# Inverting the blocks of a delta rule: 16 by 16 on VectorE, the rest by merges, and 16 filter taps on TensorE

## The chip, the cores and the metric

The kernel runs on the 8 cores of one Trainium2 chip. Each core takes one of 4 sequences and one half of its 1024 positions: 512 positions of its own, behind a prefix of 512. The metric is the device time in microseconds of the slowest core. Its engines are TensorE (PE), VectorE (DVE), ScalarE (ACT), GpSimd (POOL), and SyncE (SP), which issues most transfers.

## The reference

A decoder of two layers on (4, 1024, 256) in fp32: delta rule attention, cross attention, feed-forward, bank attention, cross attention, tiled feed-forward. Only the first part matters here. Its chunked delta rule inverts, for each head and each chunk of 32 positions, a unit lower triangular matrix, and its values pass two causal depthwise filters:

```python
q, k = l2norm(q), l2norm(k); v = v * beta; kb = k * beta
T = where(tri_strict, -(kb @ k.T), 0)          # per chunk
for i in range(1, c):
    T[i, :i] += T[i, :] @ T[:, :i]
T = T + eye(c)                                 # inverse of I + strict(kb k^T)
u, w = T @ v, T @ kb
for chunk: u_i = u - w @ S; o = q @ S + tril(q @ k.T) @ u_i; S += k.T @ u_i
# branches: 7 taps (local_w) and 25 taps (mid_w), per channel, over v
```

## The kernel before

The kernel works with chunks of 128, not 32, which gives the same outputs. There are 4 tiles of 128 positions in the prefix and 4 of its own, each with 4 heads of 64 channels. All is in the second block of `delta_attention` (L608 on); a block is a barrier between all engines, and each engine runs its own queue in the order written, with semaphores between them. The first block (L357) has projected, filtered and activated q, k, v.

The order in the block is this. PE turns q, k and v to rows (L618, L630). ACT copies them out of PSUM and squares q and k, DVE sums the squares and makes factors (L1063), k and q are scaled (on DVE for the prefix, on POOL L991 for the own half) and turned back (L640). PE makes the gram matrices -k k^T (L654), ACT copies them as KU (L859).

T is then built from the identity. `start_T` (L1075) puts the entries next to the diagonal in place. Each level n of `LEVELS` (L71, sizes 2 to 64, six levels) joins two blocks of size s to one of 2s, for each half and in two pairs of tiles j. POOL gathers the second halves of KU (`take_KU`, L984), ACT those of T (`take_T`, L855); PE multiplies (`products`, L684) and turns T (`turn_T`, L671); ACT copies both (`take_P`, `take_U`, L864, L879); PE multiplies again (`corrections`, L693), and DVE puts the result into T with a predicated copy (`grow`, L1085), or, for sizes 32 and 64, ACT with block copies (`grow_blocks`, L871). All six levels of the prefix (L773) come first, with the turns and gram products of the own half among them, then the six own levels (L789), with the prefix values and the S steps (`less_wS`, `take_u`, `state`, `next_S`: PE, ACT, PE, DVE) among them. With the last level done follow the own values and four steps with outputs (L808), branch turns and features.

The 64 filter taps, 32 for each of two channel halves, are DVE instructions of 128 x 512 (`conv`, L1044). Their number before each merge is written out by hand (L1110 to L1141). `br_r` is raised by the last one; PE's turns of the branches (L752) and SP's loads of the feed-forward weights (L611) wait for it. DVE's two sums over v (L1150) and the S steps of the own half follow in its queue.

## Time and profile before

| | us |
|---|---|
| median of 3 runs | 500.2 (496.76 to 513.34) |
| profiled execution | 493.56 |
| its span on the slowest core (core 0) | 491.8 |
| spans of the other cores | 488.2 to 490.6 |
| first PE instruction of the recurrence's block | 44.93 |
| PE busy, whole span | 406.6 (83%) |
| DVE busy | 315.7 (64%) |
| ACT busy | 237.7 (48%) |
| POOL busy | 64.1 (13%) |

The busy shares are means over many stages. Only the stretch from 45 to 171 us belongs to the block described here, and it has to be read from timelines. PEclk is the clock granted to TensorE as a share of 2.4 GHz. In a timeline, a line merges instructions of one kind; the number in brackets is the idle time of the engine before it, and who ended it.

### The profile page before, as it was taken

The numbers are of one execution on the slowest core, as the hardware profiler recorded it, in microseconds if no ns is written. First come the engines' busy times: TensorE is split into PE (matmuls) and PEld (weight loads), VectorE is DVE, ScalarE is ACT, GpSimd is POOL, SyncE is SP. The second block draws the span as 40 slices with busy tenths as digits, with TensorE's granted clock in tenths as the row PEclk, the third lists the DMA queues.
The fourth block names the chain that finished last, engine by engine and source line by source line (L and its number), as shares of the span: only waits on it lengthen the run. The fifth ranks groups of instructions, "written<-read, shape, count | busy, mean of one in ns | idle before, by whom it ended". The sixth has DMA issues, their size and how long they took to land.

```text
span 491.8 us, 7187 instructions; the slowest of 8 cores (488.2 to 491.8 us)
## 1 busy us (share of the span) xinstructions
PE 406.6 (83%) x2391; PEld 325.0 (66%) x2393; DVE 315.7 (64%) x823; ACT 237.7 (48%) x651; POOL 64.1 (13%) x74
## 2 busy tenths in 40 slices
PE   2994789999989799978799788899999986995850
PEld 1463678889987458864678257588888875874520
DVE  0586696788975957454857997638511435477567
ACT  1566778784864242235577645122222574880200
POOL 8000256231207500001001100000000000001000
PEclk9987999999999955978899999999999998899585
DMA  7530000000022055632000041400000000000001
GB/s 177 157 136 3 0 1 2 2 1 1 2 75 98 0 143 125 162 114 82 1 1 2 0 173 32 140 0 2 1 1 0 1 0 1 2 0 1 0 1 43
DMA packets 22950, 20.71 MB, mean 42 GB/s; under 512 B 10635, under 2 KB 21400, under 8 KB 22400
## 3 DMA queue, kind: packets, MB, share of 16 engines
q1 hardware_dynamic: 22784, 20.23, 13.6%
q0 software_dynamic: 128, 0.02, 0.3%
q8 instruction: 19, 0.31, 0.3%
q14 instruction: 19, 0.16, 0.1%
HBM read 19.68 MB, written 0.56 MB: 41 GB/s over the span
## 4 chain that ended last, share of the span: by engine, by line
PE 33%; DVE 13%; ACT 7%; issue 3%; ACTq 0%; DVEq 0%
PE PS L2034 6%; PE PS L2041 6%; PE PS L1562 5%; PE PS L1544 3%; ACT sc L1572 2%; PE PS L2122 2%; PE PS L1998 2%; PE PS L2499 2%; PE PS L2114 1%; PE PS L295 1%; DVE sc L1608 1%; PE PS L1675 1%; PE PS L1553 1%; PE PS L1837 1%; PE PS L2012 1%
## 5 line engine op out<-in xcount | busy, mean ns | idle before, releaser
L1054 DVE SCALAR_TENSOR_TENSOR branch<-ywq,midw,branch 128x512 f32<-128x512 f32 x48 | 36.0, 815 | 0.1
L2034 PE MATMUL PS<-bias,bk 128*128 128x256 f32 x128 | 32.8, 381 | 1.5 <-ACT bias L301 1.5
L2041 PE MATMUL PS<-bv,xvw 128*128 128x256 f32 x128 | 32.5, 379 | 0.0
L2075 ACT ACTIVATE xvw<-PS 128x256 f32<-128x256 f32 x32 | 12.3, 384 | 40.8 <-PE PS L2034 40.7
L989 POOL COPY kT<-KU 128x512 f32<-128x512 f32 x24 | 19.6, 819 | 82.6 <-ACT KU L862 44.6
L1572 ACT ACTIVATE sc<-PS,minus_max,rq 128x78 f32<-128x78 f32 x64 | 25.7, 433 | 5.4 <-DVE minus_max L1601 5.3
L2034 PEld LDWEIGHTS PS<-bias,bk 128*128 128x128 f32 x128 | 24.0, 190 | 5.1 <-ACT bias L301 2.0
L2041 PEld LDWEIGHTS PS<-bv,xvw 128*128 128x128 f32 x128 | 24.3, 190 | 3.4
L2391 POOL TENSOR_TENSOR resid<-xa,bet 128x512 f32<-128x512 f32 x2 | 2.5, 1270 | 176.2 <-DVE xa L253 176.2
L1562 PE MATMUL PS<-xvw,pT 128*128 128x256 f32 x80 | 20.5, 411 | 0.2 <-ACT pT L1580 0.2
L1562 PE MATMUL PS<-O,pT 128*128 128x256 f32 x80 | 19.8, 401 | 0.2 <-ACT pT L1580 0.2
L1562 PEld LDWEIGHTS PS<-xvw,pT 128*128 128x128 f32 x80 | 15.9, 206 | 3.5 <-issue 1.2
L1562 PEld LDWEIGHTS PS<-O,pT 128*128 128x128 f32 x80 | 16.0, 205 | 2.6 <-issue 0.4
L478 DVE SCALAR_TENSOR_TENSOR acckv<-rawkv,convw,acckv 128x512 f32<-128x512 f32 x24 | 16.1, 746 | 2.2 <-ACT acckv L445 2.1
L689 PE MATMUL PS<-T_pre,kT 128*128 128x128 f32 x96 | 13.2, 280 | 4.7 <-POOL kT L989 2.1
L2122 PE MATMUL PS<-xT,ywq 128*128 128x256 f32 x64 | 15.3, 387 | 1.5 <-ACT xT L301 1.5
L301 ACT ACTIVATE xT<-PS 128x512 f32<-128x512 f32 x8 | 4.8, 597 | 23.4 <-PE PS L295 23.4
L1553 PE MATMUL PS<-ident,sc 128*128 128x128 f32 x80 | 11.6, 287 | 4.8 <-DVE sc L1608 4.7
L1572 ACT ACTIVATE sc<-sc,minus_max 128x77 f32<-128x77 f32 x32 | 11.0, 348 | 9.4 <-DVE minus_max L1594 9.3
L674 PE MATMUL PS<-ident,qT 128*128 128x128 f32 x96 | 14.6, 275 | 1.0 <-ACT qT L857 1.0
L689 PEld LDWEIGHTS PS<-T_pre,kT 128*128 128x128 f32 x96 | 11.7, 191 | 5.7 <-POOL kT L989 3.8
L1580 ACT ACTIVATE pT<-PS 128x512 f32<-128x512 f32 (+1 forms) x24 | 11.2, 526 | 8.6 <-PE PS L1553 8.5
(450 smaller groups left out, 1050.4 us busy)
## 6 DMA issues: line engine op xcount, KB each, us to landing
bk<-in_L_xattn_Wkv SPq DMA_DIRECT2D x1, 2048.0 KB
bv<-in_L_attn_k SPq DMA_DIRECT2D x1, 2048.0 KB, 11.3
bk<-in_L_attn_kT SPq DMA_DIRECT2D x1, 2048.0 KB, 8.2
bv<-in_L_attn_v SPq DMA_DIRECT2D x1, 2048.0 KB, 9.8
bias<-biasrow SPq DMA_DIRECT2D x16, 77.0 KB, 2.8
ywq<-in_L_ffn_w1T SPq DMA_DIRECT2D x1, 1024.0 KB, 6.0
ywo<-in_L_ffn_w2T SPq DMA_DIRECT2D x1, 1024.0 KB, 8.7
ywq<-in_L_xattn_Wq SPq DMA_DIRECT2D x1, 1024.0 KB, 6.2
```

What stands on the lines that cost most here:

```text
L478: do(dve.scalar_tensor_tensor(acc_of(o, own), raw_of(o, own, k), convw[:, o, k:k + 1], acc_of(o, own), ALU.mult, ALU.add), convd if k == K ...
L674: m = pe.transpose(PS[:, NB * own + 2 * j, q * P:(q + 1) * P], Tsec[:, j, q * P:(q + 1) * P], ident[:, :])
L689: m = pe.matmul(PS[:, NB * own + 2 * j + 1, q * P:(q + 1) * P].rearrange("p (h n s) -> p h n s", h=2, s=s), KUsec[:, j, q * P:(q + 1) * P] ...
L989: do(pool.tensor_copy(KUsec[:, j, :].rearrange("p (h n s) -> p h n s", h=2 * H, s=LEVELS[n + 1]), seconds_of(all_heads(KU, own, j), LEVELS ...
L1054: do(dve.scalar_tensor_tensor(dst, v, by, dst, ALU.mult, ALU.add), br_r if job == len(taps) - 1 else None, lag=1)
L1544: m = pe.matmul(PS[:, bank, first * KP:(first + 2) * KP], lhs, rhs, start=True, stop=True)
L1553: m = pe.transpose(PS[:, 4 + n, k % 4 * P:(k % 4 + 1) * P], sc[:, b % 2, :, :].rearrange("p h m -> p (h m)")[:, k * P:(k + 1) * P], ident[ ...
L1562: m = pe.matmul(PS[:, 7, 0:D], pT[:, k, :], self.valued[:, k, :], start=k == 0, stop=k == KC - 1)
L1572: do(act.activation(sc[:, b % 2, s, 0:self.keys], src, ACT.Exp, bias=nm[:, b % 2, s:s + 1], scale=1.0 if self.rq is None else self.rq[:, b ...
L2034: m = pe.matmul(PS[:, 4 + k % 2, 0:W], bk[:, c, n * P:(n + 1) * P], xsT[:, c, half * W:(half + 1) * W], start=c == 0, stop=c == ND - 1)
L2041: m = pe.matmul(PS[:, 6 * half + i, 0:D], gl[:, k % 3, i * P:(i + 1) * P], bv[:, n, :], start=n == 0, stop=n == BC - 1)
L2122: m = pe.matmul(PS[:, base + 1 + j % 3, o % 2 * W:(o % 2 + 1) * W], ywq[:, c, o * P:(o + 1) * P], xT[:, c, half * W:(half + 1) * W], start ...
```

## The change

T is no longer built up from the identity through sizes 1 to 8. ACT copies, from the gram matrices in PSUM, the diagonal blocks of 32 to a scratch tile (`blocks_out`, four copies of 32 partitions). DVE (`solve`) transposes it in blocks of 32, so that each partition holds whole blocks of 16 by 16, inverts these along the free axis by doubling (2, 4, 8: product, sum, product, sum), transposes back, and DVE and ACT place the results on the diagonal of T (`placed`, `place`). Levels 16, 32 and 64 remain as they were, the first by `grow` on DVE, the others by `grow_blocks` on ACT.

16 of the 25 wide taps of channel half 0 become PE products with diagonal matrices, which POOL makes in the first block (in T_own's memory) and which are summed in one PSUM bank; ACT copies the sum to `branch`. The other 48 taps stay on DVE in another order. `midw`, needed early, moves from SP's loads to those of POOL's queue. T_pre and T_own begin as zeros. q and k get separate turns, sums and factors; the own k is scaled on DVE, the negated own k is made by POOL. The first own products wait for both masks of q k (`am`), as before; the prefix's S steps move behind the own levels, and the feed-forward loads also wait for `t0`. The diff, cut to this:

```diff
-LEVELS = [1, 2, 4, 8, 16, 32, 64]
+LEVELS = [16, 32, 64]
+BLK = 16
+QD = 32
+PE_TAPS = 16
...
+        conv_loads += [(midw[:, :, :], chunks(A["L0_attn_mid_w"]))]
...
-                            for m in (T_pre, T_own):
-                                do(pool.tensor_copy(m[:, :, :].rearrange("p t (h n) -> p (t h) n", h=H), rows(ident[:, :], NB * H)), lag=1)
+                            do(pool.memset(T_pre[:, :, :], 0.0), lag=1)
+                            pool.wait_ge(conv_in, 16 * len(conv_loads))
+                            for k in range(PE_TAPS):
+                                do(pool.tensor_scalar(tapw[:, k, :], ident[:, :], midw[:, 0, k:k + 1], None, ALU.mult), lag=1)
...
+                mid1 = [(1, 1, k, KM, midw) for k in range(KM)]
+                others = [(0, c, k, KL, localw) for k in range(KL) for c in range(ND)] + [(1, 0, k, KM, midw) for k in range(PE_TAPS, KM)]
+                taps = [t for two in itertools.zip_longest(mid1, others) for t in two if t]
+                first_of_PE = taps.index((1, 0, PE_TAPS, KM, midw))
...
+                        sp.wait_ge(t0, 8)
...
+                        def mid_taps(ks):
+                            for k in ks:
+                                m = pe.matmul(PS[:, TAP_BANK, :], tapw[:, k, :], window(0, k, KM), start=k == 0, stop=k == PE_TAPS - 1)
...
 
-                        turn_qk(0)
+                        turn_k(0)
+                        turn_k(1)
+                        mid_taps(range(0, 2))
+                        turn_back_k(0)
+                        mid_taps(range(2, 4))
+                        products_of(0, False, gp)
+                        turn_q()
+                        mid_taps(range(4, 10))
                         turn_v(0)
-                        turn_qk(1)
-                        turn_back(0)
-                        products_of(0, False, gp, range(NJ))
+                        mid_taps(range(10, PE_TAPS))
+                        turn_v(1)
                         for n in range(NL):
                             for j in range(NJ):
                                 products(0, n, j)
                                 turn_T(0, n, j)
+                            if n == 0:
+                                turn_back_k(1)
                             if n == 1:
-                                turn_v(1)
-                            if n == 2:
-                                turn_back(1)
-                            if n == 3:
-                                products_of(1, False, gp, range(NJ))
-                            if n > 3:
-                                products_of(1, True, kqm, (n - 4,))
+                                turn_back_q()
                             for j in range(NJ):
                                 corrections(0, n, j)
-                        pe.wait_ge(am, NJ)
+                            if n == 1:
+                                products_of(1, False, gp)
+                        products_of(1, True, kqm)
+                        turn_all(0)
 
                         for n in range(NL):
                             for j in range(NJ):
                                 products(1, n, j)
                                 turn_T(1, n, j)
-                            if n == 0:
-                                turn_all(0)
                             if n == 1:
                                 values(0)
-                            if n > 2:
-                                less_wS(n - 2)
+                            if n == 2:
+                                state(0)
                             for j in range(NJ):
                                 corrections(1, n, j)
-                            if n > 1:
-                                state(n - 2)
+                        less_wS(1)
                         turn_all(1)
+                        state(1)
                         values(1)
+                        less_wS(2)
+                        state(2)
                         start_u(NB)
+                        less_wS(3)
+                        state(3)
                         start_u(NB + 1)
...
+                        def blocks_out(own):
+                            act.wait_ge(gp, of_pair(own, NJ - 1))
+                            if own:
+                                act.wait_ge(sqr, 3 * NJ)
+                            for q in range(P // QD):
+                                r = slice(QD * q, QD * q + QD)
+                                dst = scratch_of(own)[r, 0:QD * BLK].rearrange("p (c u i) -> p i u c", u=2, i=NB * H)
+                                src = PS[r, NB * own:NB * own + NB, :].rearrange("p b (g n) -> p (b g) n", n=P)[:, :, QD * q:QD * q + QD].rearrange("p i (u c) -> p i u c", u=2)
+                                do(act.activation(dst, src, ACT.Copy), ex_r, lag=1)
+
+                        def place(own):
+                            act.wait_ge(zt_r, own + 1)
+                            if own:
+                                act.wait_ge(tz, 1)
+                            for q in range(2):
+                                for u_ in range(2):
+                                    do(act.activation(placed(own, q, u_), solved(own, q, u_), ACT.Copy, scale=halves[QD * q:QD * q + QD, u_:u_ + 1]), t0, lag=1)
...
+                        for own in range(2):
+                            for j in range(NJ):
+                                take_k(own, j)
+                        take_back_k(0)
+                        blocks_out(0)
                         for j in range(NJ):
                             take_kk(0, j)
+                        for j in range(NJ):
+                            take_q(j)
+                        for j in range(NJ):
+                            take_v(0, j)
+                        place(0)
+                        take_taps()
...
+                            if n == 0:
+                                for j in range(NJ):
+                                    take_v(1, j)
+                            if n == 2:
+                                blocks_out(1)
...
+                        for j in range(NJ):
+                            take_kk(1, j)
+                        take_all(0)
+                        place(1)
...
+                        pool.wait_ge(tp_p, 1)
+                        do(pool.memset(T_own[:, :, :], 0.0), tz, lag=1)
                         take_KU(0, 1)
                         normalise(0)
+                        normalise(1)
+                        minus_own(0)
+                        minus_own(1)
                         take_KU(0, 2)
-                        normalise(1)
-                        take_KU(0, 3)
                         scale_v(0)
-                        take_KU(0, 4)
+                        take_KU(1, 0)
                         scale_v(1)
-                        take_KU(0, 5)
-                        for n in range(NL):
-                            take_KU(1, n)
+                        take_KU(1, 1)
+                        take_KU(1, 2)
...
+                        def solve(own):
+                            flat = scratch_of(own)
+                            Y, O, N, T, tmp, X_ = flat[:, 0:512], flat[:, 512:1024], flat[:, 1024:1280], flat[:, 1280:1536], flat[:, 1536:2048], flat[:, 512:576]
+                            dve.wait_ge(ex_r, 4 * (own + 1))
+                            do(dve.transpose(O, Y))
+                            by_row = O.rearrange("p (c u r) -> p c u r", u=2, r=BLK)
+                            Nv = N.rearrange("p (c r) -> p c r", r=BLK)
+                            do(dve.tensor_scalar(Nv, by_row[:, :, 0, :], halves[:, 0:1], None, ALU.mult))
+                            do(dve.scalar_tensor_tensor(Nv, by_row[:, :, 1, :], halves[:, 1:2], Nv, ALU.mult, ALU.add))
+                            do(dve.tensor_copy(tile_of(T, 1, (2 * (BLK + 1), BLK // 2)), tile_of(N, 1, (2 * (BLK + 1), BLK // 2))))
+                            for s in (2, 4, 8):
+                                n, step = BLK // (2 * s), 2 * s * (BLK + 1)
+                                for p in range(n) if s < 8 else (0,):
+                                    at, cube = p * step, [s, s, s]
+                                    prod = tmp[:, p * s ** 3:(p + 1) * s ** 3].rearrange("p (c a k) -> p c a k", c=s, a=s)
+                                    do(dve.tensor_tensor(prod, tile_of(N, at + s, (0, s), (1, s), (BLK, s)), tile_of(T, at, (BLK, s), (0, s), (1, s)), ALU.mult), lag=0 if p == n - 1 else n - 1)
+                                do(dve.tensor_reduce(X_[:, 0:n * s * s], tmp[:, 0:n * s ** 3].rearrange("p (x k) -> p x k", k=s), X, ALU.add))
+                                for p in range(n):
+                                    at = p * step
+                                    prod = tmp[:, p * s ** 3:(p + 1) * s ** 3].rearrange("p (c a k) -> p c a k", c=s, a=s)
+                                    do(dve.tensor_tensor(prod, tile_of(T, at + s * (BLK + 1), (0, s), (1, s), (BLK, s)), tile_of(X_, p * s * s, (s, s), (0, s), (1, s)), ALU.mult), lag=0 if p == n - 1 else n - 1)
+                                do(dve.tensor_reduce(tile_of(T, s, (step, n), (BLK, s), (1, s)), tmp[:, 0:n * s ** 3].rearrange("p (n c a k) -> p n c a k", n=n, c=s, a=s), X, ALU.add))
+                            do(dve.transpose(flat[:, 0:512], tile_of(T, 0, (BLK, BLK), (0, 2), (1, BLK))), zt_r)
+                            if own:
+                                dve.wait_ge(tz, 1)
+                            for q in range(2, 4):
+                                for u_ in range(2):
+                                    do(dve.tensor_scalar(placed(own, q, u_), solved(own, q, u_), halves[QD * q:QD * q + QD, u_:u_ + 1], None, ALU.mult), t0d, lag=1)
 
...
+                        scale_k(0)
+                        unit_blocks(0)
                         for j in range(NJ):
-                            dve.wait_ge(tcp, j + 1)
-                            do(dve.tensor_tensor(two_tiles(kt[:, duo(0, j), :]), two_tiles(kt[:, duo(0, j), :]),
-                                                 bc(ss[:, 0, 1, 2 * j * H:2 * (j + 1) * H].rearrange("p (t h) -> p t h", t=2), DH), ALU.mult), nrm, lag=1)
+                            sum_squares(1, j)
                         for j in range(NJ):
                             minus_back(j)
+                        factors(1)
                         dve.wait_ge(delta_in, 16 * (len(delta_loads) + len(router_loads)))
+                        solve(0)
+                        scale_k(1)
                         for j in range(NJ):
-                            start_T(0, j)
+                            sum_squares(2, j)
+                        factors(2)
+                        do(dve.tensor_scalar(stat_of(2, 1), stat_of(2, 1), 1.0, None, ALU.mult), kf_r)
+                        unit_blocks(1)
+                        conv(2)
                         for n in range(NL):
-                            if n == 0:
-                                sum_squares(1, 0)
-                                conv(2)
-                            if n == 1:
-                                sum_squares(1, 1)
-                                factors(1)
-                                conv(1)
-                            if n == 2:
-                                conv(5)
-                            if n == 3:
-                                conv(2)
-                                start_T(1, 0)
-                                conv(1)
-                            if n == 4:
-                                start_T(1, 1)
-                                conv(5)
-                            if n == 5:
-                                mask_kq(0)
-                                conv(3)
-                                mask_kq(1)
                             if n < ND_L:
                                 for j in range(NJ):
                                     grow(0, n, j)
+                            elif n == 1:
+                                conv(6)
+                            else:
+                                solve(1)
+                                mask_kq(0)
+                                mask_kq(1)
                         for n in range(NL):
-                            conv(7 if n == 0 else 10 if n == 1 else 5 if n < ND_L else 7)
+                            conv((4, 7, 7)[n])
                             if n < ND_L:
                                 for j in range(NJ):
                                     grow(1, n, j)
-                            if n > 1:
-                                next_S(n - 2)
+                        next_S(0)
+                        conv(4)
+                        next_S(1)
+                        conv(4)
+                        next_S(2)
+                        conv(3)
+                        next_S(3)
                         conv(len(taps))
```

## Rows read from the trace of the kernel before

**Rows 1.** Span of core 0.

```profile
core 0: 491.8 us, clock 0.908
```

**Rows 2.** Busy by stage: PE, PEld, DVE, ACT, POOL, PEclk, DMA share, GB/s.

```profile
56.00:97.00 41.00, 36.11 (x325) 33.49 (x326) 31.77 (x51) 33.28 (x71) 20.47 (x26) 1.00 0.01 2
...
97.00:140.00 43.00, 40.92 (x366) 39.24 (x366) 39.65 (x58) 31.63 (x69) 8.82 (x10) 1.00 0.01 2
```

**Rows 3.** Timeline of DVE, own half: start us, us, instruction.

```profile
103.72 2.46 DVE L1089 COPY_PREDICATED T_own<-pairs,PS 128x512 f32<-128x512 int32 x2 [1.42 <-PE PS L698]
...
105.98 7.39 DVE L1054 SCALAR_TENSOR_TENSOR branch<-ywq,midw,branch 128x512 f32<-128x512 f32 x10
...
120.25 1.43 DVE L1089 COPY_PREDICATED T_own<-pairs,PS 128x512 f32<-128x512 int32 x2
...
142.31 1.21 DVE L1145 TENSOR_REDUCE sm<-O 128x16 f32<-128x1024 f32 x1
```

**Rows 4.** Timeline of PE: transposes, a level, prefix values, 512 columns.

```profile
17.77 3.60 PE L389 MATMUL PS<-xpT,wqkv 128*128 128x512 f32 x8
...
77.34 1.13 PE L689 MATMUL PS<-T_pre,kT 128*128 128x128 f32 x8
...
97.37 1.08 PE L689 MATMUL PS<-T_own,kT 128*128 128x128 f32 x8
...
109.90 3.79 PE L720 MATMUL PS<-vb,U 128*128 128x64 f32 x32
...
121.14 1.08 PE L689 MATMUL PS<-T_own,kT 128*128 128x128 f32 x8
...
122.06 0.60 PE L674 MATMUL PS<-ident,qT 128*128 128x128 f32 x4
...
124.27 1.99 PE L698 MATMUL PS<-O,U 128*128 128x128 f32 x16
```

**Rows 5.** Timeline of ACT: gram copies, copies of P.

```profile
54.68 2.06 ACT L862 ACTIVATE KU<-PS 128x512 f32<-128x512 f32 x4 [1.40 <-PE PS L667]
...
58.54 0.77 ACT L868 ACTIVATE W_pre<-PS 64x256 f32<-64x256 f32 x2
```

**Rows 6.** Timeline of DVE: small and middling instructions.

```profile
31.80 0.19 DVE L112 SCALAR_TENSOR_TENSOR ss<-ss 128x32 f32<-128x32 f32 x1
31.90 0.18 DVE L113 SCALAR_TENSOR_TENSOR ss<-ss 128x32 f32<-128x32 f32 x1
...
46.68 0.69 DVE L1060 TENSOR_REDUCE ss<-ywo 128x8 f32<-128x512 f32 x1 [2.79 <-ACT ywo L837]
...
50.14 1.29 DVE L1103 TENSOR_TENSOR kt<-kt,ss 128x512 f32<-128x512 f32 x2
...
55.40 2.47 DVE L1078 COPY_PREDICATED T_pre<-pairs,PS 128x256 f32<-128x256 int32 x4 [1.60 <-ACT KU L862]
...
182.69 0.41 DVE L1425 TENSOR_SCALAR wo<-wo,mixw,onormw 128x256 f32<-128x256 f32 x1
...
202.84 0.43 DVE L1472 COPY msb<-ms 128x512 f32<-128x512 f32 x1
```

**Rows 7.** Busy and clock in stretches of 4 us, columns as in rows 2.

```profile
48.00:52.00 4.00, 4.00 (x27) 3.62 (x25) 3.12 (x12) 2.97 (x7) 0.00 (x0) 0.77 0.00 0
...
68.00:72.00 4.00, 1.91 (x17) 1.72 (x16) 3.83 (x6) 1.67 (x4) 4.00 (x5) 1.00 0.00 0
...
212.00:216.00 4.00, 0.66 (x3) 0.69 (x4) 3.18 (x14) 2.77 (x5) 0.18 (x1) 0.71 0.00 0
```

**Rows 8.** Timeline of DVE: S updates and the block's end.

```profile
148.08 0.60 DVE L1096 TENSOR_TENSOR S<-S,PS 64x128 f32<-64x128 f32 x2 [3.44 <-PE PS L736]
...
150.78 0.69 DVE L1145 TENSOR_REDUCE sm<-O 128x8 f32<-128x512 f32 x1 [2.10 <-ACT O L905]
...
158.40 0.60 DVE L1096 TENSOR_TENSOR S<-S,PS 64x128 f32<-64x128 f32 x2 [1.76 <-PE PS L736]
...
170.43 0.20 DVE L1187 TENSOR_SCALAR F<-s_ 128x64 f32<-128x64 f32 x1
```

279 lines of the change are left out of this document (163 added, 116 removed).

## The prediction

> **What bounds the kernel now.** I read the spans of all cores first (all eight agree, so core 0 stands for them [rows 1]), then busy time by stage, then the timelines of VectorE (DVE), TensorE (PE), ScalarE (ACT) and GpSimd (POOL) across the recurrence, 45 to 171 us. The rest of the span is untouched code behind a block boundary: what the recurrence's block gains or loses, the kernel does. Two stretches differ [rows 2]. From 56 to 97 us (prefix half) PE is busy 36.1 and ACT 33.3 of 41 us, DVE 31.8: a ring PE, ACT, PE, DVE per level. From 97 to 140 us (own half) DVE is busy 39.65 of 43: there DVE sets the pace, since convolution taps stand in its queue ahead of each merge. Ten taps take 7.39 us, 0.74 each, and the merge for which PE has long finished comes behind them [rows 3]. The taps end at 142.3 [rows 3]; then comes the serial chain of S updates, to 170.6 us [rows 8].
>
> **What goes.** (a) Four of six levels below 16, in each half, are replaced by a solver; a level of 16 joins 32 and 64: three of six levels go per half. One level costs PE two product groups, two turns and the corrections: 2 x 1.08 (0.9 start to start) + 2 x 0.45 + 2.0 = 4.7 us, so 6 levels are 28 us of PE [rows 4]. On ACT each loses two copies for P and one for U per pair, 2 x (0.77 + 0.50) [rows 5], and the take of T. POOL loses half its 24 gathers, all off the path. (b) DVE loses the start copies (8 of about 0.65, from 4 in 2.6) and 12 of 16 merges (four of these at 1.23, the others at 0.72 [rows 3, 6]): 5.2 + 10.7 = 16 us. (c) 16 of 64 taps go to PE: 16 x 0.74 = 11.8 us off DVE. Sum off DVE: about 28 us.
>
> **What comes.** (d) The solver on DVE, once per half, 25 dependent or nearly dependent instructions. An independent small one follows at 0.10 us, a dependent one after its 0.19 and a 0.04 gap [rows 6]. Two transposes of 512: no row shows one; from above it is bounded by the merge of runs of two, 1.23 us [rows 3], from below by a plain copy of 512, 0.43 [rows 6]. I take 0.69, that of a product or reduction of 512, as it streams as many elements: 2 x 0.73. Splitting halves: two of 256 elements, 2 x 0.45 = 0.90. A copy of 8: 0.21. Size 2: two groups of four small products, 2 x 0.51, two reductions, 2 x 0.22 = 1.46. Size 4: 1.30. Size 8: two products of 512 and two reductions of 512, 4 x 0.73 = 2.92 [rows 6]. Sum 8.25. Then four placements of 256 elements at 0.36: 1.5. Their inner stride is 16 or 32 elements; if that counts as the runs of two do, the products, transposes and placements cost 1.2 to 1.3 and 0.7 instead, 3.6 us more per half. I take the low value, since the doubling was seen on predicated copies alone, and keep 9.75 + 3.6 = 13.35 for the range. (e) Further DVE work: sums of squares and factors in three kinds instead of two, the own k scaled on DVE (1.29) and not on POOL, two memsets: about 5 us. DVE in all: +2 x 9.75 + 5 - 28 = -3.5 us. So nearly no load goes; what can win is order: a shorter ring, and taps out of the way of merges.
>
> The Trainium skill, VectorE: DVE Perf Modes, section on the errata of SBUF-source instructions, says that each instruction pays a fixed latency, so many small ones pay it many times. That speaks against (d). Its fp32 form, (N+151)/0.96 ns, gives as an estimate 0.69 us at 512 and 0.17 at 8, and by it, with no overlap of the small ones, a solver of about 8.9 us; rows 6 show 0.69 and 0.17 to 0.19, so the trace agrees, and the sum goes by the rows.
>
> (f) 16 tap products on PE: a fp32 product is two records, 8 records of 512 columns take 3.60 us, so 0.90 a tap and 14.4 us in all [rows 4]. They lie in PE's wait for the first solver. (g) ACT: blocks out, 4 copies in 2.06 as for the kk copies [rows 5], their replacement per half 4 placements of 256 elements, 1.5. They write with an inner stride that no ACT row has; 0 from below, and 2.06 again, as if doubled, from above. (h) In the first block POOL makes 16 diagonal tiles, and midw joins the loads that ACT, DVE and PE wait for. POOL is idle there otherwise and the two initial copies go; if midw lands late, ACT's first take waits: 0 to 2 us, I take 0. The load of the FFN weights now also waits for the own placements, long before the last tap; nothing.
>
> **The new schedule, from the same start.** Up to the products of the prefix nothing moves: the first gram product reaches ACT at 54.7 before [rows 5], the second a microsecond later. Two taps stand ahead of the turn back; PE's clock rises near 49.8 (0.5 for 1.84 us of the window 48 to 52 [rows 7]), and they end at 50.9 when k is scaled at 50.8 [rows 6]; two more end at 53.8, products at 55.9. Blocks out to 58.1. Solver to 66.4, placed at 68.0. Behind it stand PE's last taps: 12 x 0.9 plus transposes from 55.9 end at 68.6, the copy of the taps on ACT at 69.3, the last v turn at 69.9. So solver 0 has 1.9 us of cover, and level 16 starts at 69.9 (before: 77.3 [rows 4]).
> Level 16: products and turns 2.7, turn back 0.9, corrections 2.0, merge: 76.3. POOL, which now zeroes T_own only behind the last PE tap, then gathers, scales q and negates the own k; by its idle time it keeps ahead of PE. Level 32 with the q turns: corrections end 81.1. Only then do PE's own gram products come, 81.1 to 83.1. DVE, with 8 taps done, has waited since 80.8. ACT's blocks out end at 85.3: a new stall of 4.5 us that takes away part of the gain. Solver 1 to 93.6, placed 95.1, two masks of kq (1.3 each) 97.7, and the first own products wait for the masks. Behind that wait in PE's queue stand all own levels, the prefix values and every S step. Before, own level 2 began at 97.4 and own level 16 at 121.1 [rows 4]; now own level 16 begins at 97.7: 23.4 us earlier.
>
> **Clock.** PE has little between 85.8 and 94.6 (6 of 9 us) and nothing from 94.6 to 97.7. Before, in 212 to 216, with PE busy 0.66 of 4 us, the clock had fallen to a mean of 0.71, and in 48 to 52, after the block's start at 44.9, it came back only about 5 us after work began [rows 7]. I take it as fallen (1.2 GHz): one own level's products and turns, 2.7 at 2.4 GHz, take 5.4: +2.6 (the last turn is warm). The Trainium skill, TensorE: Matmul & The Clock Gate, What's actually happening, holds the slow clock to be the default state and activity what releases it; by it the first own level runs slow, and the sum keeps 2.6 us, which stand in it from rows 7 in any case.
> Own level 16 then ends at 105.8. DVE's 7 + 7 taps end at 116.2, values of the prefix (2.0 + 3.8 on PE) push the corrections of 32 to 115.1, level 64 ends at 121.4. The T turn, u, state and S steps of the prefix are now behind it: S of tile 3 is ready at 132.0, and DVE waits in it for some 6 us, more than before, as PE to ACT to PE to DVE handoffs stand there in series. The last 11 taps: 8.2, 140.2. Two sums, 2.4: 142.6. First own S 143.2, before 148.7 [rows 8]: -5.5. In the tail the turns of the branches are early, so DVE's 2.1 us of waiting at 150.8 and 0.3 behind it go: -2.4 more. The rest (158.4 to 170.6) is a continuous DVE run and stays [rows 8]. Sum: **-7.9 us**.
>
> **Rivals.**
> (1) Forecast, -8: 0.47. Its own range is -11 to -4 (solver placements and ACT's strides 0 to 4 worse, block one 0 to 2 worse, the cold clock worth 0 to 2.6).
> (2) The clock stays up in both pauses and the two transposes cost as a copy: -7.9 - 2.6 - 0.5 on solver 1 and 1 on later handoffs = about -12. For: with PE busy 1.91 of 4 us in 68 to 72 it stayed at 1.00 [rows 7]. Against: the new lull is longer. 0.23.
> (3) Little change: DVE's strided products and transposes at the double price. Solver 1 adds 3.6, solver 0 adds 3.6 - 1.9 = 1.7, and the now longer pause of PE in solver 0 costs another 2.5 in clock: -7.9 + 7.8 = about 0. 0.18.
> (4) Slower: the solver itself becomes the bound. Its place is DVE, with PE, ACT and all later taps behind it; solver 0 counts above 1.9 us, solver 1 in full. It decides against the change from (7.9 + 1.9) / 2 = 4.9 us more per half, so at 13.1 us against 8.25; slower by 2% (+10) from 9.9 more, at 18 us. That needs all 25 instructions at twice their rows; against that stands every small row here. 0.12.
> That the change does not do what it says (levels gone, but the chain set by taps) is within (3): DVE's load falls by 3.5 only.
>
> **Numbers.** The profiled execution took 493.56 us for a span of 491.8; the three runs shown have a median of 500.2, 1.3% higher. The sum gives 483.9 of span, 485.7 for that execution, and 492 against the median. Two per cent, about what a measurement of this kernel can tell, is 10 us. Case 2 and a quarter of case 1 pass it: faster 0.36. Slower by over 2%: most of case 4, 0.10. Within: 0.54. The range reaches from case 2 with the spread of the runs (483) to case 3 and a little beyond (502).
>
> **What would show it.** Right: a DVE group of transposes near 0.7 us and a solver near 8 us, twice; PE's taps ahead of 69 us; own level 16 starting near 98 us; a DVE wait of 4 to 5 us for ACT's blocks ahead of solver 1; PEclk below 1 behind it; last tap near 140; the block ending near 163. Wrong: solvers over 10 us; a chain that waits on POOL (own minus k, gathers of KU); the clock low in the prefix levels; or a last tap after 145 us.

## The result: slower, not faster

The changed kernel took 504.41 us (median of 4 runs, 504.2 to 505.94), the kernel before 498.48 beside it; the ratio is 1.016, 95% interval 1.013 to 1.019. The forecast was 492 in 483 to 502. By the bound of 2% this is no change, but the sign is clear and the time lies outside the range. In some executions the cores of a die run at a lower clock; the ratios leave such executions out (504.35 us stand against 496.3 in this one), and the block numbers of e1 below are of the four cores, 0, 1, 6 and 7, that show none of it. The profiled execution spans 502.5 us against 491.8 [rows 1].

Below, core 7 of the changed kernel stands against core 0 of before. "The block" runs from VectorE's first sum of squares to its MEMSET of ones; its numbers are medians over eight cores, counted from that start. It took 124.3 us before and 130.2 after, 6.0 more where 7.9 less were forecast.

The first lines of the page of the changed kernel:

```profile
span 502.5 us, 6728 instructions; the slowest of 8 cores (497.0 to 502.5 us)
PE 406.4 (81%) x2185; PEld 316.6 (63%) x2185; DVE 313.8 (62%) x862; ACT 228.8 (46%) x618; POOL 65.5 (13%) x79
```

Only GpSimd's busy time grew, by 1.4 us. TensorE's did not fall either, though half its levels are gone: it has the taps now, and its mean granted clock is 0.875 instead of 0.908. The loss is waiting, and work slowed behind the waits, so only the timelines show it. VectorE's, from the first solver to the masks of q k ahead of own level 16 (start, length, line, operation, and in brackets the wait before it):

```profile
60.61 0.71 DVE L1207 STREAM_TRANSPOSE U<-U 128x512 f32<-128x512 f32 x1 [4.70 <-ACT U L937]
...
65.97 1.02 DVE L1218 TENSOR_TENSOR U<-U 128x512 f32<-128x512 f32 x1
...
69.52 0.71 DVE L1225 STREAM_TRANSPOSE U<-U 128x512 f32<-128x512 f32 x1
70.27 1.90 DVE L1230 TENSOR_SCALAR T_pre<-U,halves 32x256 f32<-32x256 f32 x4
...
94.73 0.71 DVE L1207 STREAM_TRANSPOSE ywo<-ywo 128x512 f32<-128x512 f32 x1 [5.61 <-ACT ywo L937]
...
103.76 2.65 DVE L1230 TENSOR_SCALAR T_own<-ywo,halves 32x256 f32<-32x256 f32 x4
106.45 2.48 DVE L1235 TENSOR_TENSOR aT<-PS,maskI 128x512 f32<-128x512 f32 x4
```

Both solvers wait for ScalarE's block copies, 4.70 and 5.61 us. The solvers last 9.6 (60.61 to 70.23) and 9.0 us. ScalarE's timeline shows why the waits are long, and what stands behind the copies:

```profile
56.26 4.22 ACT L937 ACTIVATE U<-PS 32x512 f32<-32x512 f32 x4 [3.12 <-PE PS L730]
60.50 2.07 ACT L953 ACTIVATE KU<-PS 128x512 f32<-128x512 f32 x4
...
70.33 2.72 ACT L945 ACTIVATE T_pre<-U,halves 32x256 f32<-32x256 f32 x4 [4.82 <-DVE U L1225]
...
90.42 4.21 ACT L937 ACTIVATE ywo<-PS 32x512 f32<-32x512 f32 x4
...
100.18 2.06 ACT L953 ACTIVATE KU<-PS 128x512 f32<-128x512 f32 x4
104.24 2.07 ACT L977 ACTIVATE U<-PS 128x512 f32<-128x512 f32 x4 [1.99 <-PE PS L744]
106.16 2.72 ACT L945 ACTIVATE T_own<-ywo,halves 32x256 f32<-32x256 f32 x4
```

The four block copies take 4.22 us, the four KU copies of as many elements per partition 2.07; one alone lasts 1.04 us against 0.60. And TensorE:

```profile
73.73 1.11 PE L687 MATMUL PS<-ident,ywq 128*128 128x128 f32 x4 [4.36 <-ACT branch L927]
74.63 1.91 PE L754 MATMUL PS<-T_pre,kT 128*128 128x128 f32 x8
...
96.10 3.36 PE L763 MATMUL PS<-W_pre,U 128*128 128x128 f32 x16 [3.13 <-ACT U L972]
...
109.08 1.13 PE L754 MATMUL PS<-T_own,kT 128*128 128x128 f32 x8 [3.63 <-DVE aT L1235]
...
110.64 1.91 PE L754 MATMUL PS<-T_own,kT 128*128 128x128 f32 x8
...
151.06 1.83 PE L821 MATMUL PS<-ident,branch 128*128 128x128 f32 x8 [4.14 <-DVE branch L1167]
```

These are its four waits of over 3 us, and behind each the same work takes longer, at own level 16 from the second group of products on: 1.91 us for eight records that took 1.08 before [rows 4]. The windows of that core give the granted clock (the column behind the five engines):

```profile
72.00:76.00 4.00, 2.27 (x11) 2.28 (x12) 3.76 (x12) 3.77 (x7) 0.00 (x0) 0.59 0.00 0
96.00:100.00 4.00, 3.36 (x16) 3.07 (x16) 3.65 (x19) 2.32 (x6) 0.00 (x0) 0.58 0.00 0
108.00:112.00 4.00, 2.92 (x19) 2.96 (x20) 3.93 (x6) 3.39 (x7) 1.05 (x1) 0.79 0.00 0
152.00:156.00 4.00, 2.85 (x15) 2.48 (x13) 3.91 (x7) 2.35 (x5) 3.04 (x4) 0.50 0.91 250
```

A mean of 0.50 is its lower level, 1.2 GHz. From 76 to 80 us it was 0.55. So the clock was down behind every one of the four waits, in the prefix levels 16 and 64 and in the tail too, where the sum had it at full speed.

### The profile page after: what moved, and what is told of

It reads as the page before. It is cut to its first block, busy times and chain, and to the rows that moved or that the text cites. A ratio compares the mean times of both kernels' runs of the same rounds, so it can differ in the third digit from the quotient of the medians.

```text
span 502.5 us, 6728 instructions; the slowest of 8 cores (497.0 to 502.5 us)
## 1 busy us (share of the span) xinstructions
PE 406.4 (81%) x2185; PEld 316.6 (63%) x2185; DVE 313.8 (62%) x862; ACT 228.8 (46%) x618; POOL 65.5 (13%) x79
## 4 chain that ended last, share of the span: by engine, by line
PE 32%; DVE 15%; ACT 6%; issue 3%; ACTq 0%; DVEq 0%
PE PS L2184 6%; PE PS L2191 6%; PE PS L1712 4%; PE PS L1694 3%; PE PS L2272 2%; ACT sc L1722 2%; PE PS L2649 2%; DVE sc L1758 1%; PE PS L2264 1%; PE PS L301 1%; PE PS L1825 1%; PE PS L1703 1%; PE PS L1987 1%; PE PS L2637 1%; PE PS L2162 1%
## 5 line engine op out<-in xcount | busy, mean ns | idle before, releaser
L2184 PE MATMUL PS<-bias,bk 128*128 128x256 f32 x128 | 34.2, 394 | 1.5 <-ACT bias L307 1.5
L2191 PE MATMUL PS<-bv,xvw 128*128 128x256 f32 x128 | 34.4, 396 | 0.0
L2191 PEld LDWEIGHTS PS<-bv,xvw 128*128 128x128 f32 x128 | 25.4, 199 | 3.8
L1167 DVE SCALAR_TENSOR_TENSOR branch<-ywq,midw,branch 128x512 f32<-128x512 f32 x33 | 24.5, 781 | 0.2
L1090 POOL COPY kT<-KU 128x512 f32<-128x512 f32 x12 | 9.3, 786 | 68.1 <-ACT KU L953 50.4
L1694 PE MATMUL PS<-O,hidden 128*128 128x160 f32 x64 | 15.0, 406 | 3.1 <-ACT spare L1725 2.3
L1712 PEld LDWEIGHTS PS<-O,pT 128*128 128x128 f32 x80 | 15.4, 197 | 2.3 <-issue 0.4
L2234 DVE TENSOR_TENSOR xb<-xa,PS 128x512 f32<-128x512 f32 x2 | 1.4, 688 | 24.4 <-PE PS L2191 24.4
L1694 PEld LDWEIGHTS PS<-O,hidden 128*128 128x128 f32 x64 | 13.4, 270 | 3.9 <-ACT spare L1725 2.9
## 6 DMA issues: line engine op xcount, KB each, us to landing
bv<-in_L_attn_v SPq DMA_DIRECT2D x1, 2048.0 KB, 11.4
```

The costliest lines, as they stand in the source:

```text
L1167: do(dve.scalar_tensor_tensor(dst, v, by, dst, ALU.mult, ALU.add), br_r if job == len(taps) - 1 else None, lag=0 if same else 1)
L1694: m = pe.matmul(PS[:, bank, first * KP:(first + 2) * KP], lhs, rhs, start=True, stop=True)
L1712: m = pe.matmul(PS[:, 7, 0:D], pT[:, k, :], self.valued[:, k, :], start=k == 0, stop=k == KC - 1)
L2184: m = pe.matmul(PS[:, 4 + k % 2, 0:W], bk[:, c, n * P:(n + 1) * P], xsT[:, c, half * W:(half + 1) * W], start=c == 0, stop=c == ND - 1)
L2191: m = pe.matmul(PS[:, 6 * half + i, 0:D], gl[:, k % 3, i * P:(i + 1) * P], bv[:, n, :], start=n == 0, stop=n == BC - 1)
```

## The experiments

In the table, "own 16" is the start of own level 16 on TensorE, "last tap" the end of VectorE's last tap, "behind" the time from the block's end to VectorE's second group of BATCH_NORM_AGGREGATE, near 260 us; all in us, medians over the cores, and the ratio is against the kernel before on the same chip.

| kernel | own 16 | last tap | block | behind | ratio (95%) |
|---|---|---|---|---|---|
| before | 50.4 (own level 2) | 95.5 | 124.3 | 88.5 | 1 |
| changed | 62.6 | 104.7 | 130.2 | 89.2 | 1.016 (1.013 to 1.019) |
| changed, again | 62.6 | 105.2 | 130.9 | 89.1 | 1.017 (1.012 to 1.021) |
| e1 copies' loops | 57.8 | 100.0 | 126.0 | 89.2 | 1.008 (1.006 to 1.010) |
| e2b and half on VectorE | 56.6 | 98.8 | 125.3 | 87.0 | 1.007 (1.005 to 1.009) |
| e3 warm | 61.3 | 101.8 | 125.4 | 88.1 | 1.006 (1.002 to 1.009) |
| e4 early taps | 62.6 | 101.0 | 126.2 | 86.8 | 1.002 (0.998 to 1.007) |
| e5 all taps on VectorE | 63.4 | 118.8 | 145.6 | 86.8 | 1.043 (1.041 to 1.045) |
| e7 e1, e3, e4 together | 57.9 | 94.4 | 121.1 | 90.6 | 0.998 (0.996 to 1.000) |
| e9 before, 48 taps | - | 89.4 | 123.6 | 89.6 | 0.999 (0.996 to 1.001) |
| e10 short solver | 57.4 | 100.5 | 126.1 | 89.2 | 1.012 (1.009 to 1.015) |
| e13 placements first | 62.1 | 104.0 | 129.5 | 89.2 | 1.011 (1.007 to 1.014) |
| e14 e10 and e13 | 54.3 | 95.8 | 122.2 | 87.0 | 0.993 (0.990 to 0.996) |
| e12 changed, tail | 62.5 | 104.6 | 129.7 | 85.7 | none |
| e16 before, tail | 50.4 (own level 2) | 95.4 | 123.0 | 85.9 | 0.990 (0.986 to 0.994) |
| e8 e7 and tail | 57.7 | 94.4 | 116.6 | 85.2 | 0.981 (0.978 to 0.984) |
| e15 e8, placements first | 57.4 | 95.6 | 117.8 | 83.9 | 0.981 (0.977 to 0.985) |

**The changed kernel again**, beside e2b, e5 and e7, with no edit.

> The changed kernel as it stands, on the chip of the runs beside it, so that they can be compared with it. All theories: 1.6% slower than before, block of the recurrence about 130 us against 124.3.

It repeated itself within 0.7 us of block. Steps of that size in the block (e2b against e1, e9, e12, e13) can't be told from none; the others are larger.

**e1: are ScalarE's block copies slow by their order?** The scratch is written in the order of the PSUM read, 32 floats apart. The two loops are exchanged, so that PSUM is read with the stride and SBUF written in a row:

```diff
-dst = scratch_of(own)[r, 0:QD * BLK].rearrange("p (c u i) -> p i u c", u=2, i=NB * H)
+dst = scratch_of(own)[r, 0:QD * BLK].rearrange("p (c u i) -> p c u i", u=2, i=NB * H)
...
-.rearrange("p i (u c) -> p i u c", u=2)
+.rearrange("p i (u c) -> p c u i", u=2)
```

> The changed kernel, with the two loops of each of ACT's four block copies exchanged: the scratch is written in contiguous runs of 16 matrices, and PSUM is read with a stride of 128 elements instead. Theory A (a write with a stride of 32 elements is what doubles the copy): four copies take 2.1 us instead of 4.2, solver 0 and solver 1 start 2.1 us earlier each, own level 16 starts about 4 us earlier, the kernel is 4 us faster than the changed one. Rival B (any stride costs, on either side): 4.2 us stay, no change in time. Rival C (the chain is set elsewhere, by the late taps): copies are shorter, the time is not.

ScalarE's timeline of e1, core 7:

```profile
54.86 2.42 ACT L937 ACTIVATE U<-PS 32x512 f32<-32x512 f32 x4 [3.12 <-PE PS L730]
```

Four copies in 2.42 us instead of 4.22: the strided write cost 1.8 us in each half, the strided read nothing that shows (one copy lasts 0.59 us, a KU copy 0.60). Own level 16 came 4.8 us earlier and the block ended 4.2 us earlier, more than twice 1.8; what gave the rest was not taken apart. At own level 16 this is the largest step of the single edits that leave the output whole. In the block e1, e3 and e4 gain 4.2, 4.9 and 4.0 us, which does not rank them.

**e2b: and half of them on VectorE.** Of the four copies, two go to VectorE, in the order of e1.

```diff
-for q in range(P // QD):
+for q in range(2):
...
+for q in range(2, 4):
...
+    do(dve.tensor_copy(dst, src), ex_d, lag=3 - q)
```

> The changed kernel with ACT's block copies in exchanged loop order, and two of each four moved to DVE, which waits there anyway; ACT's copies of KU wait for DVE's. The copies then take about 1.2 us on each engine instead of 4.2 in a row. If the serial chain sets the end: 3 us less per half, 5 to 6 us less in all than the changed kernel, 1.5 us less than the exchanged order alone. If DVE's copies from PSUM cost more with a stride (1 us each and up): 3.5 to 4.5 in all.

1.2 us more at own level 16, 0.7 in the block. The expectation had 1.5 more than e1; what is left of the copies is worth little.

**e3: what does the clock cost?** Products of 512 columns whose result nobody reads stand in three pauses of TensorE: ahead of the last v turn (5), behind the turn of T (4), ahead of the turns of the branches (5).

```diff
+for _ in range(n):
+    pe.matmul(PS[:, to, :], ident[:, :], xT[:, 0, :], start=True, stop=True)
```

> The changed kernel, with idle TensorE time filled by products that nobody reads (extra work, output unchanged): 5 of 512 columns while PE waits for the tap copy and T_pre, 4 ahead of the first own product, 5 ahead of the first branch turn. Theory: the granted clock stays at 1.0 behind the three pauses; prefix level 16 shortens by about 2.3 us, own level 16 by about 1.5, the tail behind the last tap by about 2.4, in all 4 to 6 us faster than the changed one. Rival: the clock is not on the path (ACT and DVE set the steps), under 1 us.

Own level 16 came 1.3 us earlier (59.6 to 62.0 over the cores). From there to the last prefix S (96.6 us in the changed kernel, 93.7 here) it gained 1.5 more (own first level warm; my sum had priced it at 2.6), from that S to the block's end 1.9. The block is 4.9 us shorter: the clock is a second cause. What it costs ahead of own level 16 is not settled: the pause in prefix level 64 was left open, and on core 7 the clock there was 0.50 from 92 to 100 us, where the products of q k took 3.73 us, against 2.14 at the full clock.

**e4: taps into VectorE's wait.** Twelve instead of six taps ahead of the second solver.

```diff
-conv(6)
+conv(12)
```

> The changed kernel, with 12 taps instead of 6 in DVE's wait ahead of solver 1 (5.6 us idle there), so that 5 instead of 11 are left behind the last prefix S step. If the last tap sets the end, the last tap comes 4.4 us earlier and the kernel gains 3 to 4.5 us. If POOL's work beside it makes each tap 1.1 us, the six end 1 us after ACT's blocks and solver 1 starts about 1 us later; gain then 2.5 to 3.5. If the chain of T and S sets the end alone: no gain or 1 us slower.

Own level 16 did not move, the last tap came 3.7 us earlier and the block ended 4.0 earlier: six taps now lie in the wait of 5.6 us for ScalarE. In the changed kernel it matters where the taps stand.

**e5: what is the move of 16 taps worth here?** All 64 on VectorE, none on TensorE.

```diff
-[(1, 0, k, KM, midw) for k in range(PE_TAPS, KM)]
+[(1, 0, k, KM, midw) for k in range(KM)]
```

> The changed kernel with one part undone: all 64 taps on DVE, none on TensorE, no diagonal tiles; the other order is kept, so 27 taps instead of 11 stand behind the last prefix S step. If the taps off DVE are what the change lives on, the last tap comes about 11.8 us later and the kernel is 10 to 12 us slower than the changed one. If they cost as much as they give (POOL, clock, the wait for their copy), within 3 us of it: level 16 of the prefix can start at 73 instead of 74.6, but TensorE idles from 63 and runs its first levels slow.

VectorE's timeline, core 7:

```profile
145.57 19.73 DVE L1157 SCALAR_TENSOR_TENSOR branch<-ywq,midw,branch 128x512 f32<-128x512 f32 x27
```

27 taps stand in one run behind the last prefix S, and the block is 15.4 us longer, more than the 16 x 0.74 = 11.8 us of the taps. The run takes 12.2 us more than that of 11 taps (7.50 us), and the last prefix S comes 1.9 us later (98.5 for 96.6). All sixteen taps lie behind the S steps here; in other places, in VectorE's waits, they may cost less, which was not tried.

**e9: and in the kernel before?** Sixteen taps left out of it (its output lacks them), fewer between the merges.

```diff
+[(1, 0, k, KM, midw) for k in range(KM) if not 1 <= k <= 16]
...
-conv(7 if n == 0 else 10 if n == 1 else 5 if n < ND_L else 7)
+conv((4, 7, 4, 4, 5, 5)[n])
```

> The kernel before with 16 of its 64 taps left out (output is not the reference's), in the new order of the taps, and with 4, 7, 4, 4, 5 and 5 of them between the own merges instead of 7, 10, 5, 5, 5 and 7: what the taking of 16 taps from VectorE is worth by itself, at no price on TensorE. By the prediction's reading (VectorE is the bound from 97 to 142 us) the last tap comes 11.8 us earlier and the block about as much less the serial S chain's part, 6 to 10 us shorter: ratio 0.98 to 0.988. If the ring of TensorE, ScalarE and VectorE is nearly as long as the taps, the last tap gains under 6 us and the ratio is 0.99 or above.

Ratio 0.999: nothing to measure, against 0.98 to 0.988 by my reading. VectorE of e9, core 0, the first own merge and the first own S:

```profile
102.91 2.45 DVE L1091 COPY_PREDICATED T_own<-pairs,PS 128x512 f32<-128x512 int32 x2 [3.77 <-PE PS L700]
...
146.61 0.60 DVE L1098 TENSOR_TENSOR S<-S,PS 64x128 f32<-64x128 f32 x2 [6.23 <-PE PS L738]
```

Before, the same two stood at 103.72 and 148.08, behind waits of 1.42 and 3.44 us [rows 3, 8]; e9's block begins 0.44 us earlier, so the merge moved 0.4 us and the S 1.0. With fewer taps the waits grow and the merges hardly move. The last tap came 6 us earlier and the block only 0.7. In the same 43 us of the own half VectorE is busy 32.15 us in e9 instead of 39.65, TensorE 40.86 instead of 40.92 [rows 2]: TensorE was as full as VectorE there, and VectorE's taps were cover, not the bound.

**e10: how much of the solver is on the path?** Its last size is left out in both halves (its output lacks that step).

```diff
-for s in (2, 4, 8):
+for s in (2, 4):
```

> The changed kernel with the solver's last size (8) left out in both halves: two products and two reductions of 512 elements fewer each (output is not the reference's), 3.4 to 3.7 us by the trace. If each half's solver lies on the path in full (4.4 us of waiting on TensorE behind the first), own level 16 begins 7 us earlier (102 instead of 109 us) and more where TensorE stays warm, and the last tap 5 to 7 us: block about 124 to 126 instead of 130.6, ratio about 1.005. By the prediction's own step, that solver 0 has 1.9 us of cover, 5 us at own level 16. If the taps set the end of the block anyway, last tap and block move by under 2 us.

The first half's level 16 came 3.9 us earlier, but own level 16 5.3 and not the 7 of two solvers. VectorE, ScalarE and TensorE of core 7, around own level 16:

```profile
94.29 1.61 DVE L1230 TENSOR_SCALAR T_own<-ywo,halves 32x256 f32<-32x256 f32 x4
...
98.33 2.07 ACT L977 ACTIVATE U<-PS 128x512 f32<-128x512 f32 x4 [1.99 <-PE PS L744]
100.25 2.71 ACT L945 ACTIVATE T_own<-ywo,halves 32x256 f32<-32x256 f32 x4
...
103.06 1.13 PE L754 MATMUL PS<-T_own,kT 128*128 128x128 f32 x8 [3.52 <-ACT T_own L945]
```

The solver's result was there at 94.3; ScalarE placed it from 100.25, because its queue still held the KU copies and the four U copies, which wait for TensorE's turn of T. A second chain, through TensorE's turn of T and ScalarE's queue, is as long as the solver's.

**e13 and e14: the two chains apart.** ScalarE's placements ahead of its four U copies, with the full and with the short solver.

```diff
-take_all(0)
-place(1)
+place(1)
+take_all(0)
```

> The changed kernel, ScalarE's placements of the own half moved ahead of its four copies of the turned T. In the changed kernel own level 16 begins 62.6 us after the block's start; ScalarE's placements end at 108.9 us there and VectorE's masks at 108.9 too. If VectorE's chain (solver, placements, masks) is as long as ScalarE's, own level 16 does not move (62.4 to 62.7), and ScalarE's copies of U come later but are not yet wanted: block 130 to 131, ratio 1.016. If ScalarE's queue alone was the last, own level 16 comes 2 us earlier.

> The same exchange with the solver's last size left out in both halves (output is not the reference's). There own level 16 began at 57.5 us after the block's start, with TensorE waiting 3.5 us for ScalarE's placements, which stood behind 2.07 us of copies, while VectorE's masks had ended 3.8 us earlier. If ScalarE's queue held it, own level 16 comes 2 us earlier, at 55.5, and the block at 124.5 instead of 126.5. If something else stands there (the products of kq, the turns), it stays at 57.5.

With the full solver own level 16 moved 0.5 us, with the short one 3.1: each chain hides the other. In e13 the last thing is VectorE's masks, on all eight cores (core 3 is shown):

```profile
106.84 1.13 PE L754 MATMUL PS<-T_own,kT 128*128 128x128 f32 x8 [3.55 <-DVE aT L1235]
```

In the changed kernel that holds for cores 4 and 7 only. On the other six ScalarE's placements are last, as on core 0:

```profile
100.24 3.79 PE L730 MATMUL PS<-qn,kn 64*128 64x128 f32 x32 [1.94 <-ACT KU L953]
...
109.50 1.13 PE L754 MATMUL PS<-T_own,kT 128*128 128x128 f32 x8 [3.56 <-ACT T_own L945]
```

There the products of q k run slow (3.79 us, on core 7 2.14), the turn of T and ScalarE's copies of it come later, and the masks were done at 107.3, 2.2 us before. (In the repeat it is so on all eight cores.) So which chain is last depends on where the slow clock falls.

**e7, the three edits together**: e1, twelve early taps, and 3 and 3 unread products in the first two pauses.

> The changed kernel with three mends together: exchanged loop order of ACT's block copies, 12 taps in DVE's wait ahead of solver 1, and unread products on TensorE in its first two pauses (3 of 512 columns each; extra work, output unchanged). Taken one at a time they shortened the recurrence's block from 130.2 to 125.9, 126.2 and 126.0 us. If they are independent terms of one chain: 130.2 - 4.3 - 4.0 - 3 = 118 to 119 us, 5 us under the kernel before (ratio 0.99). If they share one stall: 122 to 124, no better than before.

Block 121.1: 9.1 less than the changed kernel, 3.2 less than before, yet the ratio is 0.998, since the stage behind the block is 2.1 us longer than before (90.6 for 88.5). In the tail VectorE waited 1.43 and 4.75 us for TensorE, whose clock was 0.52.

**e8: and the tail.** Two unread products ahead of the first turns of the branches, and the router's product of 512 columns moved from the second own tile to the third.

```diff
+if b == 0:
+    fill(NB, 2)
...
-if b == 1:
...
-    router_x(1)
 if b == 2:
...
+    router_x(1)
     router_x(0)
-    router_x(2)
+router_x(2)
```

> The changed kernel with all that helped so far: the loops of ScalarE's block copies exchanged (contiguous write), 12 taps instead of 6 ahead of the second solver, unread TensorE products of 512 columns in its pauses, and new against the last combination: two of them also between the first outputs and the turns of the branches, and the router's product of 512 columns moved from behind the second branch turns to the third tile. In that combination VectorE waited 1.4 and 4.75 us for TensorE between its S steps of the tail and was busy without a gap from there to the block's end, while TensorE's granted clock was 0.52 and 0.63 in 144 to 152 us. If the slow clock and the router's product hold the S chain, the two waits shrink by 3 to 5 us and the block ends 3 to 5 us earlier: 116 to 118 us, ratio to before 0.985 to 0.992. If the sums on VectorE or the tail's own chain are the bound, the block stays at 121 and the ratio at 0.998.

Windows of core 7, e7 and then e8:

```profile
144.00:148.00 4.00, 4.00 (x23) 4.00 (x21) 2.51 (x6) 1.01 (x2) 3.84 (x5) 0.52 1.01 356
```

```profile
144.00:148.00 4.00, 3.83 (x35) 3.64 (x34) 3.42 (x7) 2.36 (x6) 3.84 (x4) 1.00 0.96 283
```

Block 116.6, as expected (116 to 118), and 484.7 us, ratio 0.981, a little better than expected: the stage behind the block is shorter too, by 5.4 us against e7.

**e11 and e16: the same product moved in the kernel before.** It must be asked, since that edit has nothing to do with the change.

> The kernel before with one part of the best version's edits alone: the router's product of 512 columns, which stands behind the second pair of branch turns, moved behind the third tile. It asks how much of that version's gain the kernel before could have had. In the trace of before it is 1.88 us of TensorE at 154.72, and VectorE's S step waits 1.76 us behind it. If that wait is this product, the block is 1.8 us shorter and the ratio is 0.996; TensorE is warm there, so no more than that. If the copy by ScalarE or the sums set the time, nothing: 1.000.

e11 gave no interval, so e16 repeats it:

> The kernel before with the router's product moved, once more, beside the best version and with the runs of before on the same chip: its block was 1.6 us shorter on the six cores whose clock was not lowered, and the stage behind the block 3.1 us shorter, since TensorE now works until the router begins and its products of 512 columns there run at the full clock (4.55 us for ten records instead of 8.89). If that holds: ratio 0.990 to 0.992. If the gain of the later stage is given back before the end, 0.996. The change with all its edits is then worth the difference to e15, about 1 per cent.

The block is 1.3 us shorter and the stage behind it 2.6. The expectation of e11, at most the 1.8 us of the block and a ratio of 0.996, was a miss: two thirds of the gain lie behind the block. TensorE at the block's end, core 2, before and e16:

```profile
170.07 0.60 PE L1270 MATMUL PS<-ident,F 128*56 128x128 f32 x4 [2.03 <-PEq L608]
...
171.41 8.89 PE L1280 MATMUL PS<-fT,rw1f 56*125 56x512 f32 x10 [0.60 <-ACT fT L1360]
```

```profile
167.33 0.60 PE L1269 MATMUL PS<-ident,F 128*56 128x128 f32 x4 [0.32 <-PEq L608]
...
168.67 4.55 PE L1279 MATMUL PS<-fT,rw1f 56*125 56x512 f32 x10 [0.60 <-ACT fT L1359]
```

The product now fills TensorE until the block ends; the pause shrinks from 2.03 to 0.32 us and the router's ten records run in 4.55 instead of 8.89 us. Not all of it stays: TensorE's last product of that stage begins at 199.45 instead of 208.79 us, but then it waits 8.61 instead of 3.51 us for the next block. In all this is worth 1.0% to the kernel before. So of e8's 1.9% about 0.9 (0.981 against 0.990) belongs to the change with its edits; e15, beside e16 on one chip, has the same 0.981. Unread products were not tried in the pauses of the kernel before, and what they would give it is open.

**e12: the tail alone in the changed kernel**, with four unread products.

> The changed kernel with the tail's edits alone: that product moved, and four unread products of 512 columns (3.6 us) in TensorE's wait of 4.14 us for the last tap. Everything up to the last tap (104.7 to 105.2 us from the block's start) stays. In the changed kernel the turns of the branches, the subtraction, the start of u and the state took 1.83, 1.20, 1.81 and 1.17 us instead of 1.04, 0.66, 1.00 and 0.66 behind that wait, and VectorE's S steps waited 1.84 and 3.0 us. If these are the clock and that product, the block is 4 to 5 us shorter (126 us) and the ratio 1.007; then the best version, with four edits that act ahead of the last tap and these, is explained as their sum: 130.6 less 10.3 and 4.3. If only the product counts, 1.9 us and 1.013.

A miss: the block lost 0.5 to 1.2 us and not 4 to 5. TensorE of core 7:

```profile
151.44 1.09 PE L821 MATMUL PS<-ident,branch 128*128 128x128 f32 x8 [0.65 <-DVE branch L1169]
...
154.42 0.68 PE L789 MATMUL PS<-S,kT 128*128 128x128 f32 x4 [1.88 <-DVE S L1250]
```

The fill kept the turns warm (1.09 instead of 1.83), but two more waits followed it, 0.65 and 1.88 us, and from 155 us on the work ran slow anyway (clock 0.65 from 154 to 158 and 0.50 to 162). In e8 the wait there was 0.49 us and the clock stayed at 1.00. The other edits and the tail are therefore not a plain sum. That the tail's edit needs the earlier last tap to pay in the block fits this but is not shown: e8 also has two unread products there and not four. Behind the block 3.5 us were gained, as 2.6 in e16; the whole took 497.6 us.

**e15: the best version with the placements first** and without the three products behind the turn of T.

> The best version so far (0.981 of before) with the same exchange and without the three unread products behind the turn of T. In its sister with the same part ahead of the tail, TensorE waited 0.9 us for ScalarE's placements at own level 16. If that queue is the last thing there, own level 16 comes 0.5 to 1.5 us earlier than 57.9 us; against it, TensorE has nothing in that pause now, so that the first own level may run at the slow clock, which cost about 2.6 us of work in my prediction: block 115.5 to 118, ratio 0.978 to 0.986.

Own level 16 came 0.3 us earlier, less than the 0.5 to 1.5 expected, and ran cold, the last prefix S 1.2 later; the block is 1.2 longer (117.8 in the expected 115.5 to 118), and with 485.5 us the whole is the same as e8.

## Why the prediction was wrong, by its steps

- **"There DVE sets the pace", in the own half of the kernel before: wrong.** e9 took 16 taps away and gained 0.7 us of block. The rows that I quoted for it had the answer: the merge waited 1.42 us for TensorE [rows 3], and TensorE was busier than VectorE, 40.92 of the 43 us [rows 2]. In the changed kernel the place of the taps does count (e4, e5).
- **"Blocks out, 4 copies in 2.06 as for the kk copies": the term that was mis-sized first**, at 4.22, in both halves (e1). The prediction had that doubling before it, "0 from below, and 2.06 again, as if doubled, from above", and put it at 0 in the sum with no row for it; the upper bound was what came. The Trainium skill, SBUF — State Buffer, section "Door 1: The DMA port swizzle", says that SBUF works in lines of 16 bytes and that an access which crosses to a new line pays. The trace agrees in kind: writes 128 bytes apart took 1.05 us per 512 elements and writes in a row 0.60 (e1). That speaks for the other order of the loops, not against the change.
- **The solver, 8.25 us: 9.6 and 9.0.** The transposes were right (0.71 for 0.69). The two strided products of 512 took 1.02 instead of 0.69; the rest were small. The prediction's estimate of 8.9 us from the Trainium skill, which its sum does not use, comes to about 8.4 when its terms are added up again. The placements took 1.90 and 2.65 on VectorE for 1.5, and 2.72 on ScalarE. This lies within the 13.35 that was kept.
- **"Solver 0 has 1.9 us of cover": it has, and that was not all.** Copies, solver and placements put the placing at 73.05 instead of 68.0, 5.0 us late. TensorE, done with its taps as forecast near 69.3, waited 4.36 us, and level 16 began at 74.63 instead of 69.9. The 1.9 us of cover were the copy of the tap sum and the last v turn. But that copy stands behind the placements in ScalarE's queue, so once the placements were late both came after them, 1.6 us more: 5.0 - 1.9 + 1.6 = 4.7.
- **The clock**: the slow first own level was right, at 1.5 for 2.6 us (e3). That the prefix levels and the tail also run slow was not in the sum; the Trainium skill, TensorE: Matmul & The Clock Gate, section "What's actually happening", has the slow clock as what idleness brings, and the trace agrees: 0.59 behind 4.36 us, 0.50 behind 4.14.
- **"A new stall of 4.5 us" for ACT's blocks out**: there, at 5.61. That behind it ScalarE's own queue is as long as the solver, and on six cores the last thing (e10, e14), was not seen; I counted what VectorE waits for and not what is queued behind the copies.
- **Own level 16 at 97.7: 109.1.** On core 7 the 11.4 us are 4.7 to level 16 of the prefix, 2.3 in the prefix levels (1.6 of them the slow clock, by the same stretch of e3's core 7, 13.9 us instead of 15.5), 2.3 in the second block copies, 0.8 in the solver and 1.2 in the placements; 0.1 is left. On the cores where ScalarE's placements are last, own level 16 comes at the same time by another path, so this sum is one of two.
- **From own level 16 to the last tap**: forecast 42.5 us, measured 41.9. This part, the whole order behind the moved S steps, was right in its length; its slow first level and its last 11 taps (7.5 us for 8.2) were both a little shorter, the waits at the S steps a little longer (7.15 us for some 6).
- **The tail's waits go, "-2.4 more": they did not.** The turns of the branches wait for the last tap, which now comes when TensorE has long paused; S steps waited 1.84 and 3.00 us instead.

Together, against the forecast: the last tap ends 10.8 us late (151.0 for 140.2) and the tail adds 2.4, so the block ends 13.2 later than forecast on core 7. With -7.9 that is +5.3; the median over the cores is +6.0. Two of the signs of being wrong that the prediction named came true, the low clock in the prefix levels and a last tap after 145 us; the solvers stayed under 10. The rivals missed this as well. Rival 3 came nearest in kind, with strides and a longer pause, but put the strides on VectorE and ended at 0. Most of the effects stood somewhere in the range, one at a time; what failed was to let them meet, where each pause that grows can also slow the work behind it.

## What to carry to other kernels

Before a serial helper is put between two engines' queues, write down for each of the three queues around it what stands behind the copy in and the copy out; the longest of them, not always the helper, is the price. A busy engine is the bound only if taking work from it moves its neighbours: look at the bracket of the instruction that follows the work and at how busy the others are, or leave some work out once. Lay a relayout copy of ScalarE so that the write is in a row, and look where TensorE's pauses end: work that can be moved (here one product of the router) can be worth more as a filling of a pause than at its old place.

## What the runs showed of the hardware that I had not expected

ScalarE copies 32 x 512 floats from PSUM in 0.60 us with a strided read and a contiguous write, and in 1.05 with the strides exchanged. Filling one pause of 2.0 us, ahead of a stage of large products, was worth 4.3 us in the first ten records of the next stage (8.89 against 4.55), of which 2.6 us are left further on (e16); and behind a filling that left two waits of 0.65 and 1.88 us the work ran slow all the same (e12). Taps on VectorE took 1.09 to 1.10 instead of 0.74 us in stretches where GpSimd was working (83 to 89 us of the changed kernel); no run took that apart. On one and the same kernel the clock fell at different places on different cores: the products of q k took 2.14 us on two cores of the changed kernel, 3.06 on one and 3.71 to 3.79 on five.
